# Last slots of an attention stage: context loaded and reduced in four pieces, outputs and rounding interleaved differently

### What does this kernel compute?

```python
# layer 1: attention over a memory, three rounds, weights by entmax15
for _ in range(3):
    scores = einsum('bhsd,hnd->bhsn', xi, K) * beta      # 2048 tokens, 8 heads, 512 memory rows
    w = entmax15(scores)                                  # square(clip(x - tau, 0))
    xi = einsum('bhsn,hnd->bhsd', w, V)
x = x + heads_joined(xi) @ Wo.T

# layer 2: product with a context tensor (4 x 512 x 512), both sides rounded to fp8
def _fp8_quant_dequant(x):
    amax = max(abs(x)); scale = 448.0 / maximum(amax, 1e-12)
    return clip(x * scale, -448, 448).astype(float8_e4m3fn).astype(float32) / scale
x = x + bmm(_fp8_quant_dequant(layernorm(x)), _fp8_quant_dequant(ctx)) + bias

# layer 3: x + feed-forward with block-scaled int8 rounding
```

### Which lines change?

The one load of the context becomes four, each as soon as one head's part of `X` is free; the residual loads (`x1`) get waits of their own too. The maximum is found in four pieces, at the end of DVE's slots 96, 97 and 98 (one, one and two pieces), and joined. POOL shares the maximum at the start of its slot 100, ahead of that slot's weights. On ACT `late_root` comes first in slots 96 and later, and scaling and lifting are put between the squares and evacuations of slots 100 and 101. DVE finds the scale at the end of slot 100 and then starts rounding. The output passes are split by head over slots 98 to 101.

```diff
+LAST_OUTPUTS = {3: [(0, range(4)), (1, range(4))],
+                2: [(2, range(4)), (0, range(4, 5)), (1, range(4, 5))],
+                1: [(2, range(4, 6)), (0, range(5, 6)), (1, range(5, 6))],
+                0: [(t, range(6, 7)) for t in range(QT - 1)] + [(QT - 1, range(7))]}
+CONTEXT_MAX = {0: (0,), 1: (1,), 2: (2, 3)}
...
+    def find_part_max(self, vec, parts, c):
+        vec.tensor_reduce(parts[:, c:c + 1], self.flat(self.src, c), AX.X, ALU.max, apply_absolute_value=True)\
+            .then_inc(self.part_max, 1)
+
+    def join_max(self, vec, parts):
+        vec.wait_ge(self.part_max, NCH)
+        vec.tensor_reduce(self.amax[:, 0:1], parts, AX.X, ALU.max).then_inc(self.own_max, 1)
... (SP)
-            sp.wait_ge(turned, NC * (CHAINS - 4))
-            sp.dma_start(res["context"], io["ctx"].rearrange("b (k p) n -> p (b k) n", p=P)).then_inc(ctx_in, 16)
-            sp.wait_ge(turned, NC * CHAINS)
+            for c in range(NCH):
+                sp.wait_ge(turned, NC * (CHAINS - H + c + 1))
+                sp.dma_start(res["context"][:, CH * c:CH * c + CH, :],
+                             io["ctx"][c].rearrange("(k p) n -> p k n", p=P)).then_inc(ctx_in[c], 16)
             for q in range(QUARTERS - 1):
+                sp.wait_ge(turned, NC * (CHAINS - QUARTERS + q + 1))
                 sp.dma_start(res["x1"][:, QT * q:QT * q + QT, :], io["x1"][q]).then_inc(x1_in, 16)
... (POOL)
             def slot(g, trip):
+                if g == LAST - 1:
+                    context.share_max(pool)
...
-            context.share_max(pool)
... (PE)
-                if g == CHAINS + VALUES - 3:
-                    last_output(0, range(0, 4))
-                    last_output(1, range(0, 4))
-                if g == CHAINS + VALUES - 2:
-                    last_output(2, range(0, 4))
-                if g == CHAINS + VALUES - 1:
-                    for t in range(QT - 1):
-                        last_output(t, range(4, 6))
-                    last_output(QT - 1, range(0, 6))
+                for t, heads in LAST_OUTPUTS.get(LAST - g, ()):
+                    last_output(t, heads)
...
-                last_output(t, range(6, H))
+                last_output(t, range(H - 1, H))
... (ACT, slot)
+                if g >= CHAINS and EVENTS["late"](g - 1):
+                    late_root(g - 1, trip)
+                if g == LAST - 1:
+                    context.scale(act, 0)
+                    context.scale(act, 1)
                 if active(g, VALUES):
                     square(g, trip, 0)
+                if g == LAST - 1:
+                    context.lift(act, 0)
                 if g:
                     evacuate(g - 1, trip)
-                if EVENTS["late"](g - 1):
+                if g == LAST:
+                    context.scale(act, 3)
+                    context.lift(act, 2)
+                if g < CHAINS and EVENTS["late"](g - 1):
                     late_root(g - 1, trip)
...
+                if g == LAST - 1:
+                    context.scale(act, 2)
+                    context.lift(act, 1)
...
-            evacuate(CHAINS + VALUES - 1, 0)
-            context.scale_and_lift(act)
+            evacuate(LAST, 0)
+            context.lift(act, 3)
... (DVE, end of slot)
+                for c in CONTEXT_MAX.get(g - CHAINS, ()):
+                    vec.wait_ge(ctx_in[c], 16)
+                    context.find_part_max(vec, zmax, c)
+                    if c == NCH - 1:
+                        context.join_max(vec, zmax[:, :])
+                if g == LAST - 1:
+                    context.find_scale(vec)
...
-            vec.wait_ge(ctx_in, 16)
-            context.find_max(vec)
-            context.find_scale(vec)
             context.round_off(vec)
```

More of the change, by code:

```diff
@@ L48 @@
 CHAINS = QUARTERS * STEPS * H
+LAST = CHAINS + VALUES - 1
 PERIOD = STEPS * H
@@ L446, in __init__ @@
         self.nc, self.src, self.dst, self.grid, self.amax, self.low = nc, src, dst, grid, amax, low
-        self.lifted = sem(name + "_lifted")
+        self.lifted, self.part_max = sem(name + "_lifted"), sem(name + "_part_max")
         self.own_max, self.all_max = sem(name + "_own_max"), sem(name + "_all_max")
@@ L1704, in decoder_layer @@
         res["context"], res["x1"] = (room(res["X"][:, i:i + 4], F32, TT, D) for i in (0, 4))
-        res["ctx_in"], res["x1_in"], res["w_in"] = sem("ctx_in"), sem("x1_in"), [sem(f"w_in{i}") for i in range(3)]
+        res["ctx_in"], res["x1_in"], res["w_in"] = [sem(f"ctx_in{c}") for c in range(NCH)], sem("x1_in"), [sem(f"w_in{i}") for i in range(3)]
         prepare(nc, io, res)
```

### What does the profiler show before the change?

The page is one execution under the profiler, slowest core; times in us unless marked ns, Lnnn a source line. Parts: engine busy times, 40 slices in busy tenths (PEclk is TensorE's granted clock), DMA queues, the critical chain, the costliest instruction groups (busy, mean ns, idle before and its releaser), DMA issues. The chain is left out here.

```text
span 1750.9 us, 25669 instructions
## 1 busy us (share of the span) xinstructions
PE 1418.6 (81%) x4964; PEld 674.7 (39%) x4984; DVE 1581.7 (90%) x4696; ACT 1281.4 (73%) x2809; POOL 1116.7 (64%) x1956
## 2 busy tenths in 40 slices
PE   6776889999998999999899999988775042128998
PEld 3523334444454444455444445533332021113443
DVE  4667899999998999999899999999948989999887
ACT  2326899999997999999799999999864142445664
POOL 0035899999998999999799999999940420030000
PEclk9987999999999999999999999999888575558999
DMA  7200100000001000000100000000022103000000
GB/s 252 119 2 1 49 1 1 1 1 1 25 1 51 1 1 1 3 24 1 51 1 1 1 1 1 25 25 1 1 97 95 72 13 121 0 1 6 25 30 36
DMA packets 20969, 50.00 MB, mean 29 GB/s; under 512 B 3777, under 2 KB 6337, under 8 KB 18369
## 3 DMA queue, kind: packets, MB, share of 16 engines
q1 hardware_dynamic: 16576, 45.62, 7.0%
q10 hardware_dynamic: 4224, 2.66, 0.5%
HBM read 36.72 MB, written 11.53 MB: 28 GB/s over the span
## 5 line engine op out<-in xcount | busy, mean ns | idle before, releaser
L661 POOL TENSOR_SCALAR a_pooled<-X,a_tau 128x512 f32<-128x512 f32 x768 | 518.3, 690 | 0.1
L1060 DVE BATCH_NORM_STATS2 a_state<-a_pooled 128x6 f32<-128x512 f32 x768 | 501.4, 680 | 1.0 <-POOL a_pooled L661 1.0
L755 PE MATMUL a_score_ps<-kT,xi 128*128 128x512 f32 x768 | 403.4, 634 | 57.4 <-ACT xi L854 26.9
L766 PE MATMUL a_value_ps<-a_wT,v 128*128 128x512 f32 x768 | 359.0, 609 | 0.3
L1051 DVE TENSOR_SCALAR_CACHE_REDUCE X<-a_score_ps 128x512 f32<-128x512 f32 x384 | 259.4, 675 | 48.3 <-PE a_score_ps L755 36.8
L698 PE MATMUL a_turn_ps<-a_ident,X 128*128 128x128 f32 x1536 | 246.2, 285 | 48.7 <-POOL X L680 14.8
L821 ACT ACTIVATE a_summed<-X,a_ntau 128x512 f32<-128x512 f32 x384 | 274.4, 715 | 9.5 <-DVE a_ntau L980 5.7
L1056 DVE BATCH_NORM_STATS2 a_state<-a_clipped 128x6 f32<-128x512 f32 x384 | 263.0, 692 | 15.8 <-ACT a_clipped L812 15.8
L676 POOL TENSOR_SCALAR X<-X,a_ntau 128x512 f32<-128x512 f32 x384 | 259.4, 692 | 8.6
L698 PEld LDWEIGHTS a_turn_ps<-a_ident,X 128*128 128x128 f32 x1536 | 178.4, 144 | 201.4 <-issue 71.8
L826 ACT ACTIVATE a_summed<-a_summed 128x512 f32<-128x512 f32 x384 | 239.9, 625 | 6.6 <-issue 0.5
(11 more groups left out here) (199 smaller groups left out, 1842.4 us busy)
## 6 DMA issues: line engine op xcount, KB each, us to landing
raw<-in_L_ffn_W_dram SPq DMA_DIRECT2D x8, 1024.0 KB, 5.1
X<-in_x_dram SPq DMA_DIRECT2D x4, 1024.0 KB, 18.6
scratch_zT<-p_zT SPq DMA_DIRECT2D x4, 1024.0 KB, 4.4
a_zq<-scratch_zT SPq DMA_DIRECT2D x4, 1024.0 KB, 4.8
a_x<-in_x_dram SPq DMA_DIRECT2D x4, 1024.0 KB, 5.3
X<-in_ctx_dram SPq DMA_DIRECT2D x1, 4096.0 KB, 13.5
out_dram<-f_result SPq DMA_DIRECT2D x16, 256.0 KB, 2.0
scratch_x<-a_x SPq DMA_DIRECT2D x3, 1024.0 KB, 4.2
```

The costliest lines, as they stand in the source:

```text
L661: pool.tensor_scalar(pooled[:, (n + t) % POOL_RING, :], X[:, (g - j) % H, t, :], HUGE, tau[:, g % 2, j - 1, t:t + 1], ALU.min, ALU.max).th ...
L755: pe.matmul(score_ps[:, t % 2, :], xi[:, c, t * P:(t + 1) * P], kT[:, c, :], start=True, stop=True).then_inc(scores_done, 1)
L766: last = pe.matmul(value_ps[:, 0, :], v[:, n, c * HD:(c + 1) * HD], wT[:, n, :], start=n == 0, stop=n == NC - 1)
L1060: vec.bn_stats(early_stats[:, (j - 1) * QT + t, :], pooled[:, (before("pool", g) + k) % POOL_RING, :])\
```

### How long did it take before?

| | us |
|---|---|
| median of 3 runs (lowest, highest) | 1754.87 (1752.63, 1756.46) |
| profiled execution, its own time | 1752.72 |
| its span in the trace | 1750.9 |
| DVE busy in the span | 1581.7 (90%) |
| PE busy | 1418.6 (81%) |
| ACT busy | 1281.4 (73%) |
| POOL busy | 1116.7 (64%) |

### What was predicted before the run?

The context's rounding was taken to set the stage's end; the 9.07 us root wait removed, about 9 us given back, and earlier scaling moved that end from 1353 to 1346 to 1352. Likeliest gain 4 us: 1751 us, range 1743 to 1758.

### What happened to the run time?

New time over old: 1.0035, so close to no change.

The kernel became slower: 1760.58 us (median of 6 runs, 1759.16 to 1761.7) against 1754.26 us before (6 runs, 1752.63 to 1756.46), a ratio of 1.0035 with a 95% interval of 1.0022 to 1.0048.

What follows compares the result with a forecast made beforehand.

Steps and rivals of the forecast that it cites:

- the way from the sharing to the last evacuation: End of attention: scaling starts near 1312 to 1315 instead of 1323.83; four scalings and lifts on ACT delay last evacuation to about 1335.
- The time before the all-reduce: On POOL, up to 5.61 us before the sharing of the maximum, which now precedes the last weights.
- DVE's wait of 9.07 us for a square root: Behind slot 99's held-back transpose, DVE idles 9.07 us for ACT's root; the change takes this away and gives much back.
- the three costs: Maximum's pieces in DVE's slots 96 to 98, squares on ACT, output passes in slot 98: together about 9 us.
- fourteen output matmuls after the last values: On PE at the stage's end: 0.88 us each, about 12 us, so the stage ends near 1346 to 1352.
- the 26.5 us of rounding: Kernel before, stage's end: from ACT's first scaling at 1323.83 to DVE's end at 1350.37, said to be uncovered by attention work.
- The named way to the other side: 5.61 us before sharing falls fully on last weights, PE's outputs run at lower clock: stage ends about 6 us later, 1761 us.

### Why was the prediction wrong?

The forecast was 1751 us with a range of 1743 to 1758; measured were 1760.58 us, 0.35% more than the kernel before (interval 0.22 to 0.48%).

**The main cause** is the all-reduce that shares the maximum across partitions, put ahead of the last head's weights on POOL. With a plain copy in its place the attention stage's drain, from the first evacuation of the last eight heads to the last residual addition, took 106.5 us instead of 116.6 (109.4 before). The copy leaves the sharing out; the rest of the change is in place, and so the rest is not what lengthens the drain. In the kernel before the sharing held nothing up: the scale was ready at 1322.58 us, and ACT, which works in order, came to its first scaling only at 1323.83. In DVE's timeline of the kernel before, the scale's last operation is

```profile
1322.43 0.15 DVE L473 TENSOR_SCALAR amax<-amax 128x1 f32<-128x1 f32 x1
```

The all-reduce does its harm in two ways. The scale comes late, and since the change puts two scalings ahead of ACT's first square in slot 100, PE waits 5.77 us for that square instead of 2.12 with the copy. And the last weights come late: they are done 25.9 us after the last threshold instead of 5.8 before and 7.5 with the copy, of which PE, once it has nothing else to do, waits for 5.21 us. The 3.65 us more of the first wait and the 5.21 us of the second are 8.9 of the 9.3 us by which the changed kernel takes longer than the one with the copy from the last threshold to the end of the stage (47.7 and 38.4 us).

**The step that failed** is the way from the sharing to the last evacuation. The prediction let scaling start near 1312 to 1315, because the sharing, "with up to 5.61 us before it", now precedes the last weights, and let the last head be evacuated at about 1335, held up by four scalings and lifts on ACT, as if POOL were itself again when the all-reduce had ended. The time before the all-reduce was right: 5.66 us, and scaling started at 1315.73. But the last evacuation came at 1346.57, 30.8 us behind the first scaling instead of 20 to 23. With the copy it came 25.2 us behind, and 26.0 with the maximum shared through DRAM, both with POOL's weights on time. So about 5 us of the excess are POOL's, and another 2 to 6 us are a too small estimate of what ACT and PE have to do after the first scaling. For POOL two terms were missing.

- *7.4 us behind the all-reduce in which POOL runs nothing.* They stayed (7.2 us) when DVE's rounding was held back, and were gone with the copy, so they belong to the all-reduce. The trace before showed them already, in the cross stage behind this one: POOL's next operation after the other all-reduce comes 6.81 us later.
- *9.3 us by which DVE's rounding stretches POOL's gate, a small operation ahead of the additions that make the weights, and these additions* (2.30 for 0.20 and 9.86 for 2.71), because the delayed weights now fall beside it. With the rounding held until the weights were done, the same operations took 0.19 and 2.71 us. The Trainium skill's page "SBUF — State Buffer", section "Who interferes with whom", calls the port pair that DVE and POOL share an exclusive lock, and says that a DVE instruction with two SBUF inputs contends with a POOL instruction that reads SBUF. The trace agrees: four of the five large rounding operations beside the gate and the additions have two SBUF inputs, with single additions of 2.74, 3.76 and 2.72 us beside the rounding and 0.69 us beside an idle DVE. This too was there before, in the cross stage: 2.95 us each (11.79 for four) beside the rounding, against 1.40 for the twelve ahead of it.

The rows of the kernel before that show both, POOL's timeline in the cross stage:

```profile
1366.21 16.81 POOL L1192 TENSOR_TENSOR X<-X,xi 128x512 f32<-128x512 f32 x12 [12.49 <-DVE c_y L1212]
...
1393.08 0.38 POOL L464 PARTITION_ALL_REDUCE amax<-amax  x1 [10.05 <-DVE amax L459]
...
1400.27 11.79 POOL L1192 TENSOR_TENSOR X<-X,xi 128x512 f32<-128x512 f32 x4 [6.81 <-issue]
```

**What was right.** That DVE's wait of 9.07 us for a square root that ACT made late would go (it is 0.30 us) and be given back in slots 96 to 99: the last threshold came 68.8 us after the first of the last evacuations instead of 66.7, 2.1 us later, where the prediction had about the same moment. The prediction set about 9 us against that wait; the three costs that it names, 8.68 us of the maximum's pieces, three times 1.5 us of squares and 7 us of output passes, add up to 20 us, and no run took them apart, so how far the agreement is luck is not known. Right too was that fourteen output matmuls after the last values, 12 us, would end the stage: they run from 1346.36 to 1358.54, and the rounding is over at 1353.70. With the copy, where the two missing terms are gone and the scale is early, the stage ended at 1351.06, inside the predicted 1346 to 1352. One reading of the kernel before was not exact: the 26.5 us of rounding at its end are not free of attention work, since PE's last output products run beside them until 1340.5; the sum does not use it.

**The named way to the other side** gave 1761 us, close to the measured time, but by half of the mechanism. It let the time before the sharing fall in full on the last weights; 3.1 of the 5.66 us lay behind the last threshold, and what came after the all-reduce was not in it. It let PE's outputs run at the lower clock; the last ones ran at full clock, as the view by windows shows for the changed kernel (columns: stretch, length, busy time and count of PE, PE's weight loads, DVE, ACT and POOL, granted clock, DMA share, GB/s):

```profile
1346.60:1359.30 12.70, 11.94 (x28) 4.94 (x26) 8.94 (x7) 2.45 (x2) 0.00 (x0) 1.00 0.00 0
```

But the lower clock did come, behind PE's two waits: the last head's first transposes took 2.34 us instead of 1.04 at a granted clock of 0.50, and its value product 5.45 us instead of 3.60 at 0.68. How much of that reached the end of the stage was not taken apart. That 1761 came so near is therefore partly luck.

**What stays open.** The 10.1 us that the copy gave back in the drain became only some 4 to 5 us in the whole time: 1755.14 us, a ratio to the kernel before of 1.0009 (0.9999 to 1.0019), no gain. In both traces with the copy the feed-forward stage, which no edit touches, took 318.6 us against 314.7 and 314.6 before, and in its first products the PE clock rose later; why is not settled. Sharing the maximum through DRAM freed POOL as well, but the round trip took 14 us, ACT waited 5.74 us for the scale, the drain took 113.7 us and the kernel 1760.07 us; so no form of this change that keeps the sharing was shown to be faster. Not tried was the rest of the change with the all-reduce left behind the last weights, as in the kernel before.

### What carries over to other kernels?

Price a POOL custom operation by three rows, not one: the idle time before it, its own, and the idle time until the next ordinary POOL operation (5.7, 0.4 and 7.4 us here); and look for another use of it in the same trace, which shows the price even where little waits for it. A delay counts only for what its first waiter has to wait: the last weights came 20.1 us later after the last threshold than before, and PE waited 5.21 us for them. When work is moved so that POOL and DVE run side by side, compare POOL's mean per operation in a stretch that already has that pairing, not in the stretch it is moved from. A few microseconds won in one stage can be lost in a later one that the change does not touch, as in both traces with the copy here, so read the stage as well as the total.

### What did the runs show of the hardware that was not expected?

- After an all-reduce POOL ran nothing for 7.06 to 7.39 us where weights were due at once, besides 5.66 to 5.73 us before it (three traces).
- POOL's 128x512 addition of 0.69 us took up to 3.76 us beside DVE operations on 128x2048; DVE's own grew too, from 2.29 to 2.58 and from 1.23 to 1.61 us.
- Two small transfers, 128 values to DRAM (0.5 KB) and back to all partitions (64 KB), took 8.1 and 5.9 us from issue to landing; the two 1 MB loads issued around them landed in 6.4 us by the median.
- The feed-forward stage took 314.4 to 318.6 us in traces of three kernels that do the same work in it; two executions of one of them differed by 2.8 us.
- PE's granted clock was 0.50 behind waits of 5.77 and 5.21 us: groups of eight transposes took 1.97 and 2.34 us there, against 1.09 and 1.04 us in the kernel before.
